# Output products of an attention step grouped in two runs of 48 instead of four of 24, with nine slots for exponentials

### What does this kernel compute?

```python
q, k, v = xn @ Wq + bq, ctx @ Wk + bk, ctx @ Wv + bv      # 16 heads of 16
attn = softmax(clip(q @ k.T * D ** -0.5, -1e4, 1e4))      # per batch and head, 112 x 375
x = x + (attn @ v) @ Wo + bo
h = butterfly(layernorm(x) @ W_exp + b_exp, up)           # 256 -> 1024
y = butterfly(gelu(h + up_bias), down) @ W_con + b_con
return x + y + down_bias
```

### What does the change do?

The slots for exponentials are nine instead of six. Of each step's four groups of output products, the first two are issued back to back after the transposition of the maxima, and the last two back to back in the next step ahead of score pair 4. In the last step the groups are issued singly, except the last two. Score pair 7 is issued ahead of score block 7. ScalarE copies the maxima after exponential 8 instead of after exponential 9. The transpositions of the up weights in the last step stand at other places.

```diff
+PROBS = 9
...
-        first, x1T = in_turn([("probs", [P, 6 * GH * QW], F32)],
+        first, x1T = in_turn([("probs", [P, PROBS * GH * QW], F32)],
...
-                                  v_sb[b % 3][0:n, c, GH * g + j, :], probs[0:n, s % 6, j, :],
+                                  v_sb[b % 3][0:n, c, GH * g + j, :], probs[0:n, (SLABS * b + s) % PROBS, j, :],
...
                 pair(2)
                 scores_t(b, 1)
                 pair(3)
-                if not more:
-                    turn_up(2)
                 scores_t(b, 2)
-                if not more:
-                    turn_up(3)
                 if proj:
                     pe.wait_ge(S["k_done"], 2 * (b + 2) + 1)
                     project_k(b + 2, 1, JB)
+                if b:
+                    times_v(b - 1, 2)
+                    times_v(b - 1, 3)
                 pair(4)
                 scores_t(b, 3)
-                if b:
-                    times_v(b - 1, 3)
                 scores_t(b, 4)
+                if not more:
+                    turn_up(2)
                 pair(5)
...
                 scores_t(b, 6)
-                times_v(b, 0)
+                pair(7)
+                if not more:
+                    times_v(b, 0)
                 scores_t(b, 7)
-                pair(7)
+                if not more:
+                    turn_up(3)
                 if proj:
                     pe.wait_ge(S["v_done"], 2 * (b + 2) + 1)
                     project_v(b + 2, (2,), JB)
                 scores_t(b, 8)
+                if not more:
+                    times_v(b, 1)
                 scores_t(b, 9)
-                times_v(b, 1)
                 if more:
...
                     transpose_maxima(b + 1)
-                times_v(b, 2)
+                    times_v(b, 0)
+                    times_v(b, 1)
                 scores_t(b, 10)
                 scores_t(b, 11)
 
             for b in range(NB):
                 step(b)
+            times_v(NB - 1, 2)
             times_v(NB - 1, 3)
...
-                    if n >= 6:
-                        act.wait_ge(S["p_free"], n - 5)
+                    if n >= PROBS:
+                        act.wait_ge(S["p_free"], n - PROBS + 1)
...
-                take_exp(b, 8, 9)
+                take_exp(b, 8, 8)
                 if more:
                     row_of_maxima(b + 1, 0)
                     row_of_maxima(b + 1, 1)
-                take_exp(b, 10, 11)
+                take_exp(b, 9, 11)
```

More of the change, by code:

```diff
@@ L132, in program @@
         fy, fyT, flag = sb("fy", [32, 32]), sb("fyT", [32, 32]), sb("flag", [1, 1])
-        first, x1T = in_turn([("probs", [P, 6 * GH * QW], F32)],
+        first, x1T = in_turn([("probs", [P, PROBS * GH * QW], F32)],
                              [(f"x1T{i}", [P, 2 * NT], F32R) for i in range(2)])
-        probs = first[0][:, :].rearrange("p (s h t) -> p s h t", s=6, h=GH)
+        probs = first[0][:, :].rearrange("p (s h t) -> p s h t", s=PROBS, h=GH)
         x1T = [x[:, :].rearrange("p (k t) -> p k t", k=2) for x in x1T]
@@ L708, in take_exp @@
                     act.wait_ge(S["bounded"], n + 1)
-                    if n >= 6:
-                        act.wait_ge(S["p_free"], n - 5)
+                    if n >= PROBS:
+                        act.wait_ge(S["p_free"], n - PROBS + 1)
                     if b < NB - 1:
-                        af(probs[0:m, s % 6, :, 0:NQ], block_of_scores(s)[0:m], ACT.Exp).then_inc(S["exp_done"], 1)
+                        af(probs[0:m, n % PROBS, :, 0:NQ], block_of_scores(s)[0:m], ACT.Exp).then_inc(S["exp_done"], 1)
                     else:
-                        af(probs[0:m, s % 6, :, 0:NQ], block_of_scores(s)[0:m], ACT.Exp,
+                        af(probs[0:m, n % PROBS, :, 0:NQ], block_of_scores(s)[0:m], ACT.Exp,
                            accum_out=sums[0:m, b + s:b + s + 1]).then_inc(S["exp_done"], 1)
```

### Where does the old version spend its time?

One profiled execution on the slowest core, in us unless ns is written; L12 is line 12 of the kernel. 1 busy time (PEld: TensorE's weight loads), 2 busy tenths in 40 slices (PEclk: granted clock), 3 DMA queues, 4 the chain that ended last, 5 costly groups with the idle time before them and its releaser, 6 DMA issues.

```text
span 217.7 us, 4719 instructions
## 1 busy us (share of the span) xinstructions
PE 185.0 (85%) x1842; PEld 140.9 (65%) x1842; DVE 137.2 (63%) x313; ACT 121.7 (56%) x246; POOL 119.3 (55%) x96
## 2 busy tenths in 40 slices
PE   0997696799219999999999999879699699999995
PEld 0574474467106776867767677557468498889994
DVE  5691777385106867968679688796828959654111
ACT  1363344666503596685876867758549259992000
POOL 0129280089999999999999979800000263009000
PEclk9999699999857999999999999999979999999999
DMA  6759999999130550964667126000000000000111
GB/s 188 225 143 224 354 237 293 156 214 226 45 85 8 142 133 5 238 228 108 142 150 196 28 72 148 2 3 5 0 5 2 0 3 0 0 0 27 48 48 48
DMA packets 14850, 22.74 MB, mean 104 GB/s; under 512 B 3714, under 2 KB 12804, under 8 KB 14532
## 3 DMA queue, kind: packets, MB, share of 16 engines
q1 hardware_dynamic: 14016, 21.62, 40.3%
q10 hardware_dynamic: 804, 0.76, 1.3%
HBM read 8.87 MB, written 0.92 MB: 45 GB/s over the span
## 4 chain that ended last, share of the span: by engine, by line
PE 52%; DMA 13%; DVE 12%; POOL 8%; ACT 6%; SPq 4%; issue 3%; DVEq 0%; ACTq 0%; POOLq 0%
PE psum L285 9%; PE psum L577 9%; DMA cd_sb<-in_cd 7%; PE psum L561 7%; PE psum L295 6%; PE psum L323 6%; PE psum L336 6%; PE psum L306 6%; DVE negmax L848 3%; ACT qst L655 3%; DMA ctx_sb<-in_ctx 2%; DMA qst<-q_all 2%; ACT probs L712 2%; SPq L209 2%; PE psum L451 2%
## 5 line engine op out<-in xcount | busy, mean ns | idle before, releaser
L848 DVE TENSOR_REDUCE negmax<-psum 112x2 f32<-112x750 f32 x64 | 57.5, 929 | 23.7 <-PE psum L306 23.7
L712 ACT ACTIVATE probs<-psum 128x448 f32<-128x448 f32 (+1 forms) x84 | 42.8, 543 | 12.6 <-PE psum L323 10.8
L306 PE MATMUL psum<-kst,qst 96*112 96x375 bf16 x128 | 31.2, 337 | 14.8 <-DMA kst<-k_part 9.1
L323 PE MATMUL psum<-qst,kst 112*128 112x112 bf16 x384 | 31.7, 215 | 2.2 <-ACT probs L712 1.1
L323 PEld LDWEIGHTS psum<-qst,kst 112*128 112x128 bf16 x384 | 23.3, 98 | 15.8 <-issue 5.9
L285 PE MATMUL psum<-ctx_sb,wk_sb 96*128 96x375 f32 (+1 forms) x64 | 26.6, 542 | 6.5 <-DMA ctx_sb<-in_ctx 5.9
L306 PEld LDWEIGHTS psum<-kst,qst 96*112 96x112 bf16 x128 | 14.2, 135 | 21.2 <-DMA kst<-k_part 9.3
L336 PE MATMUL psum<-probs,v_sb 128*17 128x113 f32 (+1 forms) x768 | 26.2, 271 | 1.5 <-DVE o_p L930 1.4
L295 PE MATMUL psum<-wv_sb,ctx_sb 96*128 96x256 f32 (+3 forms) x96 | 23.3, 380 | 0.1
L561 PE MATMUL psum<-x1T,wup 128*128 128x384 f32 (+1 forms) x96 | 21.7, 375 | 1.8 <-DVE x1T L1125 1.8
L1306 POOL TENSOR_TENSOR rstd<-vareps,mhalf 128x2 f32<-128x2 f32 (+1 forms) x4 | 3.0, 753 | 33.9 <-DVE vareps L1110 33.9
(11 more groups left out here) (110 smaller groups left out, 318.7 us busy)
## 6 DMA issues: line engine op xcount, KB each, us to landing
kst<-k_part SPq DMA_DIRECT2D x48, 192.0 KB, 3.7
ctx_sb<-in_ctx SPq DMA_DIRECT2D x8, 281.2 KB, 6.5
qst<-q_all SPq DMA_DIRECT2D x6, 336.0 KB, 9.5
wexp_sb<-in_wexp SPq DMA_DIRECT2D x1, 1028.0 KB, 10.1
wcon_sb<-in_wcon SPq DMA_DIRECT2D x1, 1024.0 KB, 10.5
table<-in_fu SPq DMA_DIRECT2D x1, 1016.0 KB, 6.2
table<-in_fd SPq DMA_DIRECT2D x1, 1016.0 KB, 5.5
out<-x_sb SPq DMA_DIRECT2D x7, 128.0 KB, 1.7
```

The lines of the kernel that those rows point to most:

```text
L306: last = mm(psum[0:NQ, MAXB[p % 2] + m, 0:NKV], qst[0:SROW, h, b * NQ:(b + 1) * NQ], kst[0:SROW, b % 3, h, 0:NKV], start=True, stop=True)
L323: last = mm(block_of_scores(s)[:, j, :], kst[0:KROWS, b % 3, h, P * c:P * c + P], qst[0:KROWS, h, b * NQ:(b + 1) * NQ], start=True, stop=True)
L712: af(probs[0:m, s % 6, :, 0:NQ], block_of_scores(s)[0:m], ACT.Exp).then_inc(S["exp_done"], 1)
L848: dve.tensor_reduce(negmax[:, 2 * p:2 * p + 2, 0], psum[0:NQ, bank:bank + 2, 0:NKV], AX.X, ALU.max, negate=True).then_inc(S["s_done"], 1)
```

### How long did it take before?

| what | value |
|---|---|
| median of 3 executions | 217.32 us (216.92 to 221.81) |
| profiled execution, its own time | 219.49 us |
| its span in the trace | 217.7 us |
| TensorE matmul busy | 185.0 us (85%) |
| VectorE busy | 137.2 us (63%) |
| ScalarE busy | 121.7 us (56%) |
| GpSimd busy | 119.3 us (55%) |
| output products (L336), 768 instructions | 26.2 us busy |
| exponentials (L712), 84 instructions | 42.8 us busy |

### What happened to the run time?

New time over old: 1.0366, so slower.

The changed kernel takes 225.95 us (median of 4, 224.41 to 226.47) against 217.12 us of the kernel before on the same chip: 1.0366 times as long, with a 95% interval of 1.0288 to 1.0444. The profiled execution took 226.47 us, and its span is 224.7 us.

The account below looks back on a forecast made before the run. TensorE was taken to pace the repeated steps, with ScalarE against it at their end. About 0.6 us more a step makes 3 us over five; the last step adds -1 to +1: 219.8 us, range 214.5 to 222.5.

Parts of the forecast that it names:

- two runs of 48 products save some 0.5 us of TensorE time a step: TensorE, repeated steps: two runs of output products instead of four save about 0.5 us a step.
- where I had 0.27: TensorE, output products: about 0.27 us of a 0.78 us row of 24 is the change of kind.
- the saving would be lost at the end of the step: End of step: maxima copies (1.71 us) precede exponential 9, whose bank the last score block needs, so TensorE must stand still.
- the back of the step: From score block 5 on: about 6.3 us after the change, against 6.0 us before.
- The sum itself: Count from score block 5: 0.39, five exponentials of about 0.5, 0.59, about 0.4, 1.71 and 0.85, given as about 6.3 us.
- the front of the step: Front of the step: a run of 48 where 24 stood costs some 0.3 to 0.5 us more.
- the forecast of 0.6 us a step: Repeated steps: each grows by about 0.6 us, and five such steps make 3 us.
- the last step would be worth between -1 and +1 us: Last step, paced by VectorE and ScalarE: worth between -1 and +1 us.
- The rival: End of step: exponential 9 still in time, 0.5 us a step kept, about 214 us; faster by over 2% given 0.13.
- the opening claim: Repeated steps: TensorE sets the pace, working almost without a gap after the second K projection.

### Why was the prediction right in its direction and too small?

The forecast was 219.8 us (214.5 to 222.5), 2.5 us above the kernel before; the changed kernel took 225.95 us, 8.8 above. The two traces show 7.0 of these 8.8 us, and the other 1.8 stand in no trace. The main cause of the loss is ScalarE's new order: the copies of the maxima, 1.71 us, stand ahead of exponential 9, whose PSUM bank the last score block (11) needs. With that order alone put into the kernel before, the step (from one K projection to the next) grew from 14.0 to 15.15 us and the kernel took 226.84 us, as much as with the whole change. With the order alone undone in the changed kernel, and a tenth slot so that exponential 9 need not wait, the step fell from 15.2 to 14.37 us and the kernel took 221.77 us; with the tenth slot alone it stayed at 15.21. Over the whole kernel the intervals of these runs overlap, so the cause is read from steps 2 to 5, which ran at full clock in every trace.

- That two runs of 48 products save some 0.5 us of TensorE time a step: right in kind, and about right in size. A run of 48 reaches the next scores after 1.29 us, two runs of 24 after 2 x 0.71 us, and 0.10 us more goes ahead of each run; that is 0.23 us a merged pair, where I had 0.27. TensorEngine Tiling (Array Packing) of the Trainium skill, section Key Properties, says that a change of tiling mode drains TensorE; the saving at the ends of the runs agrees with that, though no run here separates it from the change of data type.
- That the saving would be lost at the end of the step, where score block 11 waits for exponential 9 behind the maxima: right. The wait is 0.92 us in each of the five repeated steps of the changed kernel.
- That the back of the step, from score block 5 to the next K projection, would grow from 6.0 to 6.3 us: this step failed in size, the back takes 6.67 us. I added up ScalarE's work as if it ran without a gap. It stands idle for 0.34 us ahead of the second copy of V, since the second V projection cannot start before the first V has left the bank that both use: that copy ends at 106.97 us in the step read, and the projection starts at 107.01. Without this gap the same work takes 6.33 us. The wait was not new; before the change 0.49 us stood there, as TensorE came to that projection later, and the count put it at nothing:

```profile
105.84 0.38 ACT L622 ACTIVATE v_sb<-psum 119x256 f32<-119x256 f32 x1 [0.49 <-PE psum L295]
```

- The sum itself also came out low: its terms (0.39, five times 0.5, 0.59, 0.4, 1.71 and 0.85 us) make 6.44 us and not 6.3.
- That the front of the step, from the K projection to score block 5, would pay 0.3 to 0.5 us for the moved group: it paid 0.54 us (8.01 to 8.55), and the forecast of 0.6 us a step had taken the lower end. So the step grew by 1.2 us, some 0.4 of the missing 0.6 in the back and 0.2 in the front, and over five steps that is 6 us and not 3.
- That the last step would be worth between -1 and +1 us: steps 6 and 7 together took 0.5 us less, within that.
- Left out: the clock. After its wait for the K that the scores of step 1 read, TensorE left half clock at 69.6 us of the changed kernel's trace (68.3 before, though it had begun 1.9 us later there), and it fell back near 179 us, behind the last step, where the kernel before held full clock; there a group of four float32 matmuls took 1.71 us instead of 0.86, and the stages behind the last step grew by 1.6 us. The change need not bring this with it: the changed kernel with ten slots had the same step of 15.21 us, lost 1.4 us in step 1 where the changed kernel lost 2.65, held full clock at 178 to 186 us, and its span was 222.6 us, not 224.7. What made the clock fall in one and not in the other stays open.
- The rival, that exponential 9 still comes in time and the kernel goes to 214 us, did not come about. Even with exponential 9 in time and a slot free for it, the step is 14.37 us, not below 14: the group moved to the front costs 0.6 us where TensorE has no gap, and the back, set by ScalarE, returns 0.25. With that move alone in the kernel before, in runs of 24, the step was 14.73 us and TensorE idled 0.77 us in the back. So the opening claim, that TensorE sets the pace of the step, holds for the front and not for the back.

The costs a step do not add up: the order alone makes 1.15 us, the move alone 0.73, the whole change 1.21. At the end of a step they hide behind one another: with the order alone the back took 7.22 us and the last score block waited 1.36, with the whole change 6.67 and 0.92, while the front went from 7.93 to 8.55. The new place of score pair 7 was not tried alone.

Perfetto Trace Analysis of the Trainium skill, section Optimization Strategy, says that the same gap repeating on the engine that should be busy can mean that there is no room for the next tile. Two runs here agree with it: on ScalarE, which sets the back of the step, exponential 9 waited 0.31 us (nine slots, old order) and 0.62 us (six slots, a run of 48 at the end) for a slot in each step. The largest repeating gap, on TensorE, is another matter: it was 0.92 us with nine slots and 0.93 us with ten, and it went with ScalarE's order. The block that waits there does want a PSUM bank, one of two; whether a third bank would close the gap no run shows.

### What carries over to other kernels?

Add up an engine's work together with the waits that the trace already shows in it: 0.34 us left out of one count made most of the error in the back of the step. Count what an instruction saves only in the stretch where its engine sets the pace: moving 24 products out of a stretch that ScalarE sets into one that TensorE fills cost 0.6 us a step and gave 0.25 back. When a queue's order is changed on one engine, ask for each instruction moved back which PSUM bank or slot it frees, and what stands in line behind the one that waits for it, here two pairs and a projection. And when work is issued later, recount its buffers at the new place: the number of slots that lets it run late must also let the next writer run early.

### What did the runs show of the hardware?

In the changed kernel a group of four float32 matmuls of 128 x 256 took 0.86 us at full clock and 1.71 us at half, and 48 output products reached the next scores after 1.29 us at full clock and 2.39 us where the clock had fallen. Executions of two kernels with the same step, the changed one with nine slots and with ten, differed by 2.1 us in span, 224.7 and 222.6, of which 1.6 us goes with the clock behind the last step. The same pause of TensorE, busy for some 0.03 us of 1.46, was followed by a fall of the clock in the changed kernel and by none in the kernel before and in the one with ten slots.
